# Scores of the first head group moved into the fourth batch's feed-forward, with other PSUM banks

## The diff under test

Other PSUM banks serve the projections of batches 2 and 3, and the up product of the fourth batch writes its four blocks to banks 4, 5, 6 and 4 again, in place of 3 to 6. Bank 3 is then free during that feed-forward. On TensorE the ten score chunks of batch 0, quad 0 are issued between the blocks of the fourth batch's products and the projections of batch 2; the projections of batch 3 go between the scores of quad 1. On VectorE six maxima stand before the fourth residual, three between its statistics and its normalisation, and one behind; the split of the first batch's queries stands before the weights of the fourth batch. GpSimd splits batch 1 right after the norm of batch 2, and the keys of batch 2 ahead of the first maxima.

```diff
--- before.py
+++ after.py
@@ -147,8 +147,8 @@
         b_ps = PS[:, 2, 0:HB + 2]
         even_ps = PS[:, 1, :].rearrange("p (k c) -> p k c", c=C)
 
-        q_ps, k_ps, v_ps = (([PS[:, n, :]] * (B - 2) + [PS[:, m, :]] * 2) for n, m in ((2, 4), (1, 5), (2, 6)))
-        tq_ps = [PS[:, 0, :]] * (B - 2) + [PS[:, 3, :], PS[:, 7, :]]
+        q_ps, k_ps, v_ps = (([PS[:, n, :]] * (B - 2) + [PS[:, m, :]] * 2) for n, m in ((2, 6), (1, 4), (2, 5)))
+        tq_ps = [PS[:, 0, :]] * (B - 2) + [PS[:, 5, :], PS[:, 7, :]]
         ring_ps = PS[:, 0:4, :]
         e_ps = PS[:, 4:7, :]
         y_ps = PS[:, 7, :]
@@ -376,6 +376,16 @@
         def split_k(eng, b, steps=range(3)):
             split(eng, b, kf, kp, kr, k_split, 4, steps)
 
+        def h_bank(g, i):
+
+            return PS[:, (4, 5, 6, 4)[i], :] if g == B - 1 else h_ps[:, i, :]
+
+        def h_before(g, i):
+
+            if g != B - 1:
+                return HB * (g - 1) + i + 1
+            return HB * g + 1 if i == HB - 1 else HB * (g - 1) + i + 2
+
         def tiles(t, b):
             return t[:, bass.ds(b * NT, NT), :]
 
@@ -556,9 +566,10 @@
                         pool.memset(v_st[:, n, :, :, 16 * n + HD], 1.0).then_inc(vst_set, 1)
                 if s == 1:
                     split_k(pool, 0)
-            pool.wait_ge(ln_done, ln(1, B - 1) + 1)
-            split_k(pool, 1)
-            split_q(pool, 1)
+                if s == B - 2:
+                    pool.wait_ge(ln_done, ln(1, s) + 1)
+                    split_k(pool, 1)
+                    split_q(pool, 1)
 
             def split_max(b, j):
 
@@ -594,8 +605,6 @@
                     pool.affine_select(out=part, in_=part, compare_op=ALU.is_ge, fill=0.0, base=0,
                                        pattern=[[0, 4], [1, P]], channel_multiplier=-1).then_inc(p_masked, 1)
 
-            pool.wait_ge(v_ok, B)
-            pool.wait_ge(vst_set, 3)
 
             def attention(b, steps=range(QUADS)):
                 for j in steps:
@@ -605,9 +614,11 @@
                             step(*at)
 
 
+            split_k(pool, B - 2)
             split_max(0, 0)
-            split_k(pool, B - 2)
             split_q(pool, B - 2)
+            pool.wait_ge(v_ok, B)
+            pool.wait_ge(vst_set, 3)
             late = iter([(split_k, 0), (split_k, 1), (split_k, 2), (split_q, 0), (split_q, 1), (split_q, 2)])
             for n, (b, j) in enumerate(((0, 2), (0, 3), (1, 0), (1, 1), (1, 2))):
                 split_max(*back(b, j, 1))
@@ -665,7 +676,7 @@
                 need(act, ffn2_done, g - 1)
                 for i in range(HB):
                     act.wait_ge(h_done, HB * g + i + 1)
-                    act.activation(hT[:, g % 2, i, :], h_ps[:, i, :], ACT.Gelu, bias=b_cols[:, i:i + 1]
+                    act.activation(hT[:, g % 2, i, :], h_bank(g, i), ACT.Gelu, bias=b_cols[:, i:i + 1]
                                    ).then_inc(gelu_done, 1)
 
             def qk(b):
@@ -782,21 +793,24 @@
                 if (kind, b) == (2, 0):
 
                     pe.wait_ge(s_max, S_CHUNKS * NQ)
+                if (kind, b) == (1, B - 2):
+
+                    pe.wait_ge(gelu_done, HB * (B - 1) + 2)
                 bank = tq_ps[b] if kind == 1 else t_ps[kind // 2]
                 for i in range(NT):
                     last = pe.transpose(bank[:, i * P:(i + 1) * P], xn[:, b, i, :], ident[:, :])
                 last.then_inc(t_done, 1)
 
-            def up(f, b):
+            def up(f, b, parts=range(HB)):
                 g = B * f + b
                 pe.wait_ge(xT_ok, ln(2 * f, b) + 1)
                 if f == 1 and b == 0:
 
                     pe.wait_ge(exp_done, E_CHUNKS * NQ)
-                for i in range(HB):
-                    need(pe, gelu_done, HB * (g - 1) + i + 1)
+                for i in parts:
+                    need(pe, gelu_done, h_before(g, i))
                     pe.wait_ge(w1_ok, HB * g + i + 1)
-                    pe.matmul(h_ps[:, i, :], w1e[:, g % 2, i * P:(i + 1) * P], xT[:, g % 2, :]).then_inc(h_done, 1)
+                    pe.matmul(h_bank(g, i), w1e[:, g % 2, i * P:(i + 1) * P], xT[:, g % 2, :]).then_inc(h_done, 1)
 
             def down(f, b, parts=range(HB)):
 
@@ -830,10 +844,14 @@
                 need(pe, qk_evac, 4 * (b - 1) + 2)
                 if b < B - 2:
                     need(pe, v_ok, b)
+                elif b == B - 2:
+                    pe.wait_ge(gelu_done, HB * (B - 1) + 3)
                 pe.matmul(q_ps[b], wqk_by_dim[:, 0:C], xT_qkv[:, :]).then_inc(qk_done, 1)
 
             def k(b):
                 need(pe, qk_evac, 4 * b)
+                if b == B - 2:
+                    pe.wait_ge(gelu_done, HB * B)
                 pe.matmul(k_ps[b], wqk_by_dim[:, C:2 * C], xT_qkv[:, :]).then_inc(qk_done, 1)
 
             def v(b):
@@ -984,27 +1002,37 @@
                     k(s - 1)
 
 
-            up(0, B - 1)
-            down(0, B - 1, (0, 1, 2))
+            up(0, B - 1, (0, 1, 2))
+            v(B - 3)
+            up(0, B - 1, (3,))
+            scores((0, 0), None, 0)
             pe.wait_ge(qk_evac, 4 * (B - 2))
-            scores((0, 0), None, 0)
             scores((0, 0), None, 1)
+            down(0, B - 1, (0,))
+            pe.wait_ge(v_ok, B - 2)
+            scores((0, 0), None, 2)
+            down(0, B - 1, (1,))
+            scores((0, 0), None, 3)
+            down(0, B - 1, (2,))
+            scores((0, 0), None, 4)
+            scores((0, 0), None, 5)
             down(0, B - 1, (3,))
-            v(B - 3)
+            scores((0, 0), None, 6)
             transposes(1, B - 2)
             q(B - 2)
+            scores((0, 0), None, 7)
             k(B - 2)
-            pe.wait_ge(v_ok, B - 2)
-            scores((0, 0), None, 2)
-            scores((0, 0), None, 3)
+            scores((0, 0), None, 8)
             v(B - 2)
-            scores((0, 0), None, 4)
-            transposes(1, B - 1)
-            for c in range(5, S_CHUNKS):
-                scores((0, 0), None, c)
-                if c in (5, 6, 7):
-                    {5: q, 6: k, 7: v}[c](B - 1)
-            attention(0, [1])
+            scores((0, 0), None, 9)
+            for what in STEPS[1]:
+                if what[0] == "S":
+                    c = int(what[1:])
+                    scores((0, 1), None, c)
+                    if c in (1, 2, 4, 6):
+                        {1: lambda b: transposes(1, b), 2: q, 4: k, 6: v}[c](B - 1)
+                elif what == "M":
+                    max_transposes(0, 0)
 
             pe.wait_ge(v_ok, B)
             pe.wait_ge(qk_evac, 4 * B)
@@ -1201,30 +1229,31 @@
 
             for s in range(B):
                 if s == B - 1:
-
-                    maxima(0, 0, 0)
-                    maxima(0, 0, 1)
+                    v_rows(s - 2)
+                    for c in range(6):
+                        maxima(0, 0, c)
                 residual(0, s, x_sb, x1_sb)
                 dve.wait_ge(ffn_res, s + 1)
                 ln_statistics(1, s, x1_sb)
+                if s == 1:
+                    split_q(dve, 0)
                 if s + 2 < B:
                     up_weights(0, s + 2)
                 if s == B - 1:
-                    v_rows(s - 2)
+                    for c in (6, 7, 8):
+                        maxima(0, 0, c)
                 normalised(1, s, x1_sb)
                 if s + 2 < B:
                     down_weights(0, s + 2)
                 if s == 1:
-                    split_q(dve, 0)
-                if 0 < s < B - 1:
-                    if s < B - 2:
-                        v_rows(s - 1)
-            for c in range(2, S_CHUNKS):
-                if c == 5:
-                    v_rows(B - 2)
-                maxima(0, 0, c)
-            v_rows(B - 1)
-            attention(0, [1, 2, 3])
+                    v_rows(0)
+            v_rows(B - 2)
+            maxima(0, 0, 9)
+            for c in range(S_CHUNKS):
+                if c == 7:
+                    v_rows(B - 1)
+                maxima(0, 1, c)
+            attention(0, [2, 3])
             with dve.Fori(1, B) as b:
                 attention(b)
```

## The computation

```python
# x: (4, 512, 128) float32; 16 heads of 8; hidden width 512
x = x + 0.5 * ffn(layernorm(x))
x = x + attn(layernorm(x))        # causal softmax attention with w_attn, w_proj
x = x + 0.5 * ffn(layernorm(x))

def ffn(x):                        # per batch, with weights made from tokens 1 to 16
    lt = x[:, 1:17, :]; even, odd = lt[:, ::2], lt[:, 1::2]
    m1 = (even[:, :4, :, None] * odd[:, :4, None, :]).reshape(B, H, D)
    m2 = (even[:, 4:, :, None] * odd[:, 4:, None, :]).reshape(B, D, H)
    h = gelu(x @ W1.T + scale * einsum('bsd,bhd->bsh', x, m1) + b1)
    return h @ W2.T + scale * einsum('bsh,boh->bso', h, m2) + b2
```

## The kernel as it stood

| what | value |
|---|---|
| time, median of 3 runs | 235.64 us (235.1 to 235.67) |
| profiled execution, its time | 236.38 us |
| profiled execution, its span | 234.7 us |
| TensorE busy | 205.9 us (88%) |
| VectorE busy | 194.4 us (83%) |
| ScalarE busy | 142.4 us (61%) |
| GpSimd busy | 106.4 us (45%) |
| mean granted TensorE clock | 0.956 |
| row maxima (L1160), busy | 116.1 us in 256 reductions |

### Profiler output for the unedited kernel

How to read it: one execution, slowest core, us unless ns; L and a number is a source line. 1 busy time by engine, 2 the same in 40 slices (tenths; PEclk the granted TensorE clock), 3 DMA queues, 4 the chain that set the end, 5 groups by cost and what they waited for, 6 DMA issues and landing times.

```text
span 234.7 us, 5963 instructions
## 1 busy us (share of the span) xinstructions
PE 205.9 (88%) x1734; PEld 106.1 (45%) x1734; DVE 194.4 (83%) x776; ACT 142.4 (61%) x255; POOL 106.4 (45%) x211
## 2 busy tenths in 40 slices
PE   0599999988858998898799999999989999999993
PEld 0567758475312232333343333433334334579663
DVE  5779979618799979999999999999999988927711
ACT  2253563615156767786778887688877796850540
POOL 3544323103757838677634364345433686403000
PEclk9999999999955569999999999999999999999999
DMA  6652200753335402633211122022200023201411
GB/s 186 162 171 101 92 0 0 268 155 116 135 137 199 142 3 71 204 120 90 67 36 50 57 68 69 2 68 68 69 2 2 1 86 101 89 3 43 139 45 45
DMA packets 21055, 20.33 MB, mean 87 GB/s; under 512 B 2086, under 2 KB 19884, under 8 KB 21036
## 3 DMA queue, kind: packets, MB, share of 16 engines
q1 hardware_dynamic: 20208, 19.57, 26.7%
q10 hardware_dynamic: 828, 0.53, 0.8%
HBM read 12.52 MB, written 7.37 MB: 85 GB/s over the span
## 4 chain that ended last, share of the span: by engine, by line
PE 62%; DVE 14%; issue 7%; POOL 6%; DMA 5%; ACT 3%; SPq 2%; ACTq 0%; DVEq 0%; POOLq 0%
PE PS L925 16%; PE PS L867 11%; PE PS L821 10%; PE PS L799 7%; PE PS L891 7%; DVE PS L1160 6%; DMA x_sb<-in_L_attn_x 2%; ACT PT L709 2%; PE PS L909 2%; DVE nmax L1160 2%; PE PS L950 2%; PE PS L787 1%; DVE xn L1068 1%; DMA k_rows<-kp 1%; PE PS L846 1%
## 5 line engine op out<-in xcount | busy, mean ns | idle before, releaser
L1160 DVE CUSTOM_DVE_ANT_0 PS<-PS,causal 128x512 f32<-128x512 f32 (+3 forms) x256 | 116.1, 527 | 11.2 <-PE PS L867 11.1
L709 ACT ACTIVATE PT<-PS 128x512 f32<-128x512 f32 x160 | 85.2, 595 | 17.1 <-PE PS L891 16.0
L594 POOL TENSOR_SCALAR_AFFINE_SELECT PT<-PT 128x512 f32<-128x512 f32 x64 | 40.3, 645 | 48.9 <-ACT PT L709 48.7
L867 PE MATMUL PS<-kb,qb 48*128 48x512 bf16 (+3 forms) x256 | 55.7, 324 | 5.7 <-DVE nmax L1160 3.4
L891 PE MATMUL PS<-qb,kb 51*128 51x128 bf16 (+3 forms) x256 | 54.1, 316 | 3.9 <-ACT PT L709 2.8
L925 PE MATMUL PS<-PT,v_st 128*32 128x256 f32 (+2 forms) x640 | 51.9, 401 | 0.0
L867 PEld LDWEIGHTS PS<-kb,qb 48*128 48x128 bf16 x256 | 18.2, 97 | 41.8 <-DVE nmax L1160 25.8
L1160 DVE DVE_READ_ACCUMULATOR2_ANT nmax<- 128x1 f32 x256 | 35.9, 140 | 0.0
L507 POOL TENSOR_TENSOR rstd<-var_eps,mhalf 128x4 f32<-128x4 f32 x12 | 12.3, 1022 | 45.9 <-DVE var_eps L1058 45.3
L821 PEld LDWEIGHTS PS<-w2e,hT 128*128 128x128 f32 x256 | 30.0, 192 | 2.0 <-issue 1.8
L821 PE MATMUL PS<-w2e,hT 128*128 128x128 f32 x256 | 30.6, 275 | 0.0
(11 more groups left out here) (92 smaller groups left out, 195.9 us busy)
## 6 DMA issues: line engine op xcount, KB each, us to landing
even_bc<-even_rows SPq DMA_DIRECT2D x8, 512.0 KB, 3.7
qb<-q_rows SPq DMA_DIRECT2D x32, 96.0 KB, 2.3
kb<-k_rows SPq DMA_DIRECT2D x32, 96.0 KB, 2.4
q_rows<-qp SPq DMA_DIRECT2D x4, 384.0 KB, 2.6
k_rows<-kp SPq DMA_DIRECT2D x4, 384.0 KB, 2.7
x_sb<-in_L_attn_x SPq DMA_DIRECT2D x4, 256.0 KB, 5.5
q_rows<-qp SPq DMA_DIRECT2D x4, 256.0 KB, 2.9
k_rows<-kp SPq DMA_DIRECT2D x4, 256.0 KB, 3.1
```

Of the source, the lines that this page charges most:

```text
L594: pool.affine_select(out=part, in_=part, compare_op=ALU.is_ge, fill=0.0, base=0, pattern=[[0, 4], [1, P]], channel_multiplier=-1).then_inc ...
L709: act.activation(PT[:, j % 2, c * 512:(c + 1) * 512], e_bank(j, c), ACT.Exp).then_inc(exp_done, 1)
L867: return pe.matmul(dst, rows_of(qb, hh, j, ROWS)[:, i * P:w], rows_of(kb, hh, j, ROWS)[:, 0:w])
L1160: return dve.tensor_tensor_reduce(out=src, in0=src, in1=causal[:, T - src.shape[1]:T], scale=-1.0, scalar=-NEG, op0=ALU.add, op1=ALU.min, ...
```

## A guess before measuring

VectorE was taken to bound the kernel where the change acts. An earlier first maximum (4.4 us) plus denser ordering (1.0) minus a slowed fourth norm (1.1) gave 4.3 us gained: 231.3 us, range 229.0 to 233.8 us.

## Timing with the edit

Run time went up by 0.91%.

| what | before | after |
|---|---|---|
| time, median of 20 runs each | 235.56 us (235.06 to 236.54) | 237.34 us (236.37 to 239.57) |
| profiled execution, its time | 236.38 us | 238.7 us |
| profiled execution, its span | 234.7 us | 237.0 us |
| mean granted TensorE clock | 0.956 | 0.950 |

The changed kernel is slower: the ratio is 1.0091, with a 95% interval of 1.0068 to 1.0115. The forecast was 231.3 us.

What follows compares the result with a forecast made beforehand.

Steps and rivals of the forecast that it cites:

- The rows of batch 0 come back sooner: Before the first scores: with the query split earlier, key rows go out at 37.7 us, not 42.86, 5.2 us sooner.
- The first maximum starts at 47.3 us: VectorE's first maximum after batch 0's scores: near 47.3 us in place of 51.73, a gain of 4.4 us.
- The head start is kept to the end: From the first maximum on, VectorE bounds the kernel, so the earlier start of 4.4 us should last to the end.
- The denser order: VectorE between 62 and 68 us: 1.04 us idle for score chunks and bank turns, about 1 us won back.
- GpSimd's split may fall on the fourth norm: Key split of batch 2 beside VectorE's norm: 3.44 us against 1.12, half the difference charged, 1.1 us.
- The sum without that charge: Whole kernel: 4.4 us from the earlier first maximum plus 1.0 us from denser ordering, before subtracting 1.1 us for the norm.
- The strongest way to the other side: Fourth feed-forward: TensorE's clock falls to half, down products and bank waits delay the residual and norm; 236.7 us.
- The chance given to slower: Whole kernel: probability 0.07 that the change makes it slower by over 0.3%.

## Looking back

### Why the prediction was wrong

The change made the kernel slower: 237.34 us against 235.56, where 231.3 were forecast. The main cause is that GpSimd's key split of batch 2 was moved beside VectorE's fourth norm. The norm took 3.44 us in place of 1.12 and left TensorE idle for 2.63 us; its granted clock then fell to half, and the three projections of batch 3, which the change had put between the score chunks of quad 1, took 2.07 us each in place of about 1.1. VectorE waited 3.63 us for TensorE in that quad, where it had waited 0.01 us. Three runs show it. With one wait that starts the split after the norm, all else as changed, the kernel took 233.73 us. With the norm as long as ever, but three throwaway products of TensorE in the gap, the projections ran at full clock and the kernel took 234.37 us. With the long norm and the half clock, but the three projections cut to a quarter of their length, it took 234.92 us.

Point by point:

- **The rows of batch 0 come back sooner, since the query split moves ahead.** Right. The key rows were issued at 38.35 us in place of 42.86. This edit alone, in the kernel before, took 234.58 us against 235.43.
- **The first maximum starts at 47.3 us, 4.4 us sooner.** Too early by 1.5 us: it started at 48.83, 2.9 us sooner. The forecast counted the wait of the last up block for its bank, but not the value product of batch 1, 1.05 us of TensorE, that the change puts ahead of that block.
- **The head start is kept to the end.** Nearly so where nothing else changed: the early query split alone gained 1.04 us at the first maximum (counted from the statistics of the second batch, the last work on VectorE ahead of the edit) and 0.85 us at the end. The whole change with the split moved behind the norm gained 3.05 us at the first maximum, counted in the same way, and 1.7 to 1.8 us at the end (235.43 to 233.73, and 1 - 0.9923 of the time).
- **The denser order wins back 1.0 us of VectorE's idle time.** Wrong in sign. From quad 0 to quad 1 VectorE waited 1.80 us, 0.3 us less than before, with 0.65 us twice for a chunk that stood behind a down block; in quad 1 its waits grew from 0.01 to 3.63 us. Even with the split behind the norm, and the projections at full clock, the waits of the two stretches came to 3.27 us against 2.13 before: 1.1 us more.
- **GpSimd's split may fall on the fourth norm; half of 2.3 us is charged.** This is the step that failed. The collision came in both traces of the changed kernel, in full (3.44 us), and it was priced at 1.1 us, as VectorE's time alone. It cost 3.6 us (237.34 against 233.73 with the split behind the norm). With the clock held up by throwaway products, but the norm as long, 2 to 3 us of that came back. So the larger part lay elsewhere: TensorE waits for that norm, and it waits in front of the last float32 projections. In the kernel before these were done at 63.7 us and the clock fell at 65.7; in the changed one the gap brought the clock down at 64.3 us, and the first of them started at 64.8.
- **The sum without that charge, a gain of 5.4 us.** Too large as well. With the split behind the norm the gain was 1.7 to 1.8 us. The head start was 3.05 us in place of 4.4, and the denser order cost 1.1 us in place of winning 1.0. So two more terms were mis-sized, but they would have left the change faster.
- **The strongest way to the other side, the clock falling during the fourth feed-forward, so that the down products and bank waits hold VectorE: 236.7 us.** It named the half clock, but neither where it came nor what it held. The clock was 1.00 through the feed-forward (48.83 to 64.11 us), and what it held were the last projections in quad 1, behind a gap that the long norm had made. That 236.7 is near to 237.34 us is luck. The chance given to slower, 0.07, was far too low.

Putting the last projections somewhere other than between the chunks of quad 1 was not tried.

The Trainium skill, in "GPSIMD Engine Reference", section "Specifications", says that GpSimd shares its SBUF interfaces with VectorE and contends with VectorE's instructions in a two-port mode or with two SBUF inputs. The trace agrees that the norm is slowed beside GpSimd, 3.44 us against 1.12; in which mode the norm runs, no row here shows. The Trainium skill says in "TensorE: Matmul & The Clock Gate", section "What's actually happening", that the throttled state is the default and activity releases it. The traces agree: the granted clock fell to 0.50 (1.2 GHz) in or right behind a stretch of 2.63 us in which TensorE sat idle, and stayed at 1.00 (2.4 GHz) when that stretch was filled.

### What to carry to other kernels

When work is moved on one engine, ask which work it will now run beside, and who waits for that work: 2.3 us on VectorE became 3.6 us of the whole kernel. Here a gap on TensorE was dear because heavy products followed it; see where the granted clock falls and keep the long float32 products on the near side of it, or keep TensorE busy until they have run. When products are placed between the chunks that feed the bounding engine, price them at half clock too.

### What the runs showed of the hardware

- A float32 norm of four 128x128 pieces on VectorE took 1.10 to 1.12 us alone and 3.43 or 3.44 us beside a GpSimd split of a 128x512 tile, in every trace where the two met. VectorE's maxima, which read PSUM and one SBUF operand, did not slow down beside GpSimd: 0.73 us both in quad 1 beside a split and without one. The weight update, which reads two 128x128 operands and a scalar for each row from SBUF, did: four pieces took 1.14 us in the kernel before, and 2.52 us in the changed one beside the key split of batch 0, as these two rows show, one of each kernel.

```profile
33.48 1.14 DVE L1095 SCALAR_TENSOR_TENSOR w1e<-even_bc,odd_s,w1T 128x128 f32<-128x128 f32 x4
```

```profile
36.47 2.52 DVE L1123 SCALAR_TENSOR_TENSOR w1e<-even_bc,odd_s,w1T 128x128 f32<-128x128 f32 x4
```

- Three float32 products of 128x512 that nothing reads, 2.84 us of TensorE put into the gap of the changed kernel, made it 3.0 us faster (237.34 to 234.37), because they kept the granted clock up for the 3.4 us of products behind them.
- The same program, the changed kernel, gave times from 236.37 to 239.57 us in two groups that differ in the mean granted clock: 0.956 to 0.964 in the 12 executions up to 237.5 us, 0.948 to 0.950 in the 8 above.
- The granted clock fell at different points of the same program, at 64.3 us in one execution of the changed kernel and at 61.9 us in another, both times with TensorE idle for 2.63 us just before or at that point.
